# A decoder layer: the first two projection units from unsplit fp32 tiles, with the weight chunks and all engine orders rearranged

**Trace summary.** The page is one execution under the profiler, slowest core; times in us unless marked ns, Lnnn a source line. Parts: engine busy times, 40 slices in busy tenths (PEclk is TensorE's granted clock), DMA queues, the critical chain, the costliest instruction groups (busy, mean ns, idle before and its releaser), DMA issues.

```text
span 187.9 us, 4006 instructions; the slowest of 8 cores (183.0 to 187.9 us)
## 1 busy us (share of the span) xinstructions
PE 168.4 (90%) x1284; PEld 129.6 (69%) x1284; DVE 130.7 (70%) x424; ACT 103.2 (55%) x289; POOL 68.9 (37%) x108
## 2 busy tenths in 40 slices
PE   7587968899999999899999699999899989997791
PEld 2186956789787979787979487886584745663560
DVE  0149987697598545767987783897988767776261
ACT  2327408699676927859349379313346356766100
POOL 8105637655948306720499326040120100002001
PEclk9969999999999999999999999999999999999879
DMA  5896369952670372041102732313002333100101
GB/s 134 197 289 246 76 113 246 189 172 42 163 243 3 70 170 100 2 89 26 56 0 56 144 102 61 88 40 85 1 3 54 99 78 81 36 1 14 46 0 56
DMA packets 17044, 17.24 MB, mean 92 GB/s; under 512 B 1856, under 2 KB 16256, under 8 KB 17024
## 3 DMA queue, kind: packets, MB, share of 16 engines
q1 hardware_dynamic: 17024, 16.98, 36.0%
HBM read 9.08 MB, written 0.52 MB: 51 GB/s over the span
## 4 chain that ended last, share of the span: by engine, by line
PE 49%; DVE 18%; DMA 9%; SPq 8%; POOL 5%; issue 5%; ACT 4%; POOLq 0%; DVEq 0%; ACTq 0%
PE bank L624 7%; PE y_bank L685 5%; SPq L431 5%; PE bank L657 5%; DMA qk_t<-qk_rot 4%; PE bank L669 4%; PE bank L576 4%; DVE wqkv_low L1120 3%; DMA fv<-in_w_qkv 3%; DVE m_max L1211 3%; PE bank L835 3%; SPq L476 3%; PE bank L646 2%; PE bank L634 2%; POOL qk_rot L526 2%
## 5 line engine op out<-in xcount | busy, mean ns | idle before, releaser
L534 POOL TENSOR_SCALAR probs<-probs,row_inv 128x128 f32<-128x128 f32 x64 | 27.7, 451 | 23.2 <-DVE row_inv L1202 23.0
L526 POOL TENSOR_TENSOR qk_rot<-qk_rot,rope_sin 128x512 f32<-128x512 f32 x16 | 23.0, 1437 | 31.8 <-DVE rope_sin L1181 31.8
L921 ACT ACTIVATE probs<-scores,neg_max 128x128 f32<-128x128 f32 x64 | 28.3, 448 | 11.3 <-DVE neg_max L1193 10.6
L1211 DVE TENSOR_REDUCE m_max<-bank 128x2 f32<-128x512 f32 x32 | 20.2, 682 | 4.8 <-PE bank L803 4.8
L1193 DVE CUSTOM_DVE_ANT_0 scores<-bank,mask_s 128x128 f32<-128x128 f32 x64 | 19.1, 351 | 4.6 <-PE bank L646 3.7
L608 PE MATMUL y_bank<-warm_tile 128*128 128x512 bf16 x64 | 19.3, 438 | 1.0 <-POOL warm_tile L511 1.0
L505 POOL TENSOR_SCALAR var_eps<-moments 128x2 f32<-128x2 f32 x6 | 1.3, 222 | 47.2 <-DVE moments L1070 47.0
L1031 ACT ACTIVATE m_probs<-bank 128x512 f32<-128x512 f32 x32 | 16.9, 597 | 2.5 <-PE bank L835 1.2
L624 PE MATMUL bank<-x_t_high,wqkv_high 128*128 128x256 f32 x64 | 14.0, 302 | 3.1 <-DVE x_t_low L1114 2.8
L1180 DVE TENSOR_TENSOR qk_rot<-bank,rope_s 128x512 f32<-128x512 f32 x16 | 10.9, 682 | 8.4 <-PE bank L624 5.7
L933 ACT ACTIVATE probs_t<-bank 128x384 f32<-128x384 f32 x32 | 13.8, 485 | 3.6 <-PE bank L657 3.4
(11 more groups left out here) (210 smaller groups left out, 403.6 us busy)
## 6 DMA issues: line engine op xcount, KB each, us to landing
qk_t<-qk_rot SPq DMA_DIRECT2D x32, 128.0 KB, 2.6
wqkv_high<-wqkv_low SPq DMA_DIRECT2D x24, 64.0 KB, 2.1
v<-in_w_qkv SPq DMA_DIRECT2D x2, 512.0 KB, 9.3
m_probs<-in_w_out SPq DMA_DIRECT2D x1, 1024.0 KB, 8.2
vectors_s<-in_vectors SPq DMA_DIRECT2D x1, 784.5 KB, 7.6
cross_ws<-in_cross_w SPq DMA_DIRECT2D x1, 768.0 KB, 7.0
x_kept<-in_routed_w SPq DMA_DIRECT2D x1, 768.0 KB, 6.6
fk_parts<-wqkv_low SPq DMA_DIRECT2D x12, 64.0 KB, 2.1
```

The lines of the kernel that those rows point to most:

```text
L526: nc.gpsimd.tensor_tensor(tile, tile, rope_sin[n % 2][:, :], ALU.add).then_inc(rot_done, 1)
L534: ins = nc.gpsimd.tensor_scalar(tile, tile, row_inv[:, n % STAT_SLOTS, t:t + 1], 1.0, ALU.mult, ALU.mult)
L921: ins = nc.scalar.activation(probs[:, n % P_SLOTS, lo:hi], scores[:, n % S_SLOTS, lo:hi], ACT.Exp, bias=neg_max[:, at, t:t + 1], scale=-1. ...
L1211: nc.vector.tensor_reduce(m_max[:, quad % 2, at:at + 2], both(ring.bank("m_scores", b, m)), AX.X, ALU.max, negate=True).then_inc(m_max_don ...
```

**Timings so far.**

- time, median of 3: 188.53 us (188.51 to 189.5)
- the profiled execution's own time: 189.72 us
- its span, slowest core: 187.9 us (cores 183.0 to 187.9)
- PE busy: 168.4 us, 90% of the span
- DVE busy: 130.7 us, 70%
- ACT busy: 103.2 us, 55%
- POOL busy: 68.9 us, 37%
- mean granted TensorE clock by core: 0.963 to 0.986
- chain that ended last, by engine: PE 49%, DVE 18%, DMA 9%, SPq 8%, POOL 5%

**Task.**

```python
# x, ctx: (16, 256, 256)
def self_attention(x, W_qkv, W_out):          # W_qkv: (256, 3072)
    q, k, v = split(x @ W_qkv, 3)             # to 16 heads, windows of 128, one window back
    q, k = rotary(q * 64 ** -0.5), rotary(k)
    sim = where(mask, -big, einsum("bhwid,bhwjd->bhwij", q, k))
    out = einsum("bhwij,bhwjd->bhwid", softmax(sim), v)
    return merge_heads(out) @ W_out
x = layernorm(x + self_attention(x, W_qkv, W_out))
x = layernorm(x + cross_attention(x, ctx, ...))
x = layernorm(x + gated_head_attention(x, ...))
```

**Change tried.** In batch 0, the first two units (q and k of group 0) multiply the landed fp32 input by the landed fp32 chunk in plain fp32, 4 products instead of 12, with no wait for a split. Their two chunks are split last of the ten, and batch 1 waits for that split before it uses them. The units, and with them the chunks' loads, come in another order (q and k of group 1 ahead of the first values). The load of the second input waits for the two plain units. All engines get new orders; of the eight `warm` steps five are left, one of them between the first units and four late in the program.

```diff
+RAW_UNITS = 2
...
-UNITS = [("q", 0, 0), ("k", 0, 0), ("v", 0, 0), ("q", 1, 0), ("v", 1, 0), ("k", 1, 0),
-         ("q", 2, 0), ("k", 2, 0), ("v", 0, 1), ("q", 3, 0), ("v", 1, 1), ("k", 3, 0)]
+UNITS = [("q", 0, 0), ("k", 0, 0), ("q", 1, 0), ("k", 1, 0), ("v", 0, 0), ("v", 1, 0), ("q", 2, 0), ("k", 2, 0), ("v", 0, 1), ("v", 1, 1), ("q", 3, 0), ("k", 3, 0)]
...
     "tensor": """
-        warm:0:0 warm:0:1 warm:0:2 warm:0:3 warm:0:4 warm:0:5 warm:0:6 warm:0:7 unit:0:0 unit:0:1 unit:0:2 unit:0:3
-        unit:0:4 unit:0:5 unit:0:6 unit:0:7 scores:0:0 scores:0:1 unit:0:8 unit:0:9 unit:0:10 scores:0:2 turn:0:0
...
+        unit:0:0 unit:0:1 unit:0:2 unit:0:3 warm:0:0 unit:0:4 unit:0:5 unit:0:6 unit:0:7 scores:0:0 scores:0:1
+        unit:0:8 unit:0:10 scores:0:2 turn:0:0 unit:0:9 unit:0:11 turn:0:1 values:0:0 scores:0:3 scores:0:4
...
+        warm_again:0:6 warm:0:1 warm_again:0:7 m_back:0:0 warm_again:0:8 warm_again:0:9 m_values:0:1 m_again:0:4
...
+        m_again:1:6 m_again:1:7 warm_again:0:15 warm_again:0:16 m_back:1:1 m_back:1:2 m_values:1:3 warm:0:2
+        m_back:1:3 hT:1:0 gate_logits:1:0 warm_again:0:17 warm_again:0:18 ffn:1:0 warm_again:0:19 warm_again:0:20
+        warm:0:3 warm_again:0:21 warm:0:4 warm_again:0:22 warm_again:0:23
...
     "vector": """
-        split:0:0 xT:0:0 split:0:1 unit:0:0 split:0:2 split:0:3 unit:0:1 split:0:4 unit:0:3 split:0:5 split:0:6
-        split:0:7 split:0:8 unit:0:5 unit:0:6 mask:0:0 unit:0:7 split:0:9 mask:0:1 norm:0:0 unit:0:9 norm:0:1
...
+        xT:0:0 unit:0:0 split:0:0 unit:0:1 split:0:1 unit:0:2 split:0:2 unit:0:3 split:0:3 split:0:4 split:0:5
+        unit:0:6 mask:0:0 split:0:6 split:0:7 norm:0:0 unit:0:7 mask:0:1 mask:0:2 norm:0:1 unit:0:10 unit:0:11
...
     "scalar": """
-        split:0:0 split:0:1 xT:0:0 split:0:2 split:0:3 split:0:4 split:0:5 split:0:6 split:0:7 unit:0:2 split:0:8
...
+        xT:0:0 split:0:0 split:0:1 split:0:2 split:0:3 unit:0:4 split:0:4 split:0:5 unit:0:5 split:0:6 split:0:7
...
-        chunk_ready = [chunks.index(c) + 1 for c in chunk_of]
+        split_order = chunks[RAW_UNITS:] + chunks[:RAW_UNITS]
+        chunk_ready = [split_order.index(c) + 1 if c in split_order else 0 for c in chunk_of]
...
                     elif name == "xT" and b + 1 < B:
 
                         sp.wait_ge(x_low_done, b + 1)
+                        for raw in range(RAW_UNITS):
+                            sp.wait_ge(*ring.is_ready("unit", b, raw))
                         sp.dma_start(x_in[:, :, :], columns(x_cols, b + 1)).then_inc(x_loaded, 16)
...
                     elif name == "unit":
 
-                        if b == 0:
+                        if b == 0 and i < RAW_UNITS:
+
+                            pe.wait_ge(x_loaded, 16 * (b + 1))
+                            pe.wait_ge(chunk_loaded[chunks.index(chunk_of[i])], 16)
+                            tile, _, _ = chunk(chunk_of[i])
+                            bank = ring.take(pe, *step)
+                            for half in range(2):
+                                for k in range(KC):
+                                    ins = nc.tensor.matmul(bank[:, half * N:(half + 1) * N],
+                                                           tile[:, k, half * P:(half + 1) * P], x_in[:, k, :],
+                                                           start=(k == 0), stop=(k == KC - 1))
+                            ins.then_inc(ring.filled(*step), 1)
+                            continue
+                        if b == 0 or i < RAW_UNITS:
                             pe.wait_ge(split_low, chunk_ready[i])
...
                     elif name == "split":
 
                         tile, high, _ = parts(i)
-                        act.wait_ge(chunk_loaded[min(i, len(chunks))], 16)
+                        loaded = chunks.index(split_order[i]) if i < len(split_order) else len(chunks)
+                        act.wait_ge(chunk_loaded[loaded], 16)
                         nc.scalar.activation(high, tile, ACT.Copy).then_inc(split_high, 1)
```

More of the change, by code:

```diff
@@ L84 @@
     "tensor": """
-        warm:0:0 warm:0:1 warm:0:2 warm:0:3 warm:0:4 warm:0:5 warm:0:6 warm:0:7 unit:0:0 unit:0:1 unit:0:2 unit:0:3
-        unit:0:4 unit:0:5 unit:0:6 unit:0:7 scores:0:0 scores:0:1 unit:0:8 unit:0:9 unit:0:10 scores:0:2 turn:0:0
-        unit:0:11 turn:0:1 scores:0:3 scores:0:4 scores:0:5 values:0:0 values:0:1 turn:0:2 unit:1:0 unit:1:1
-        turn:0:3 unit:1:2 y:0:0 y:0:1 values:0:2 values:0:3 scores:0:6 scores:0:7 turn:0:4 unit:1:3 turn:0:5 y:0:2
-        unit:1:4 unit:1:5 y:0:3 values:0:4 values:0:5 scores:1:0 y:0:4 turn:0:6 turn:0:7 unit:1:6 y:0:5 xv:0:0
@@ L90 @@
[L90 to L104, removed]
@@ L105 @@
-        m_back:1:2 m_values:1:3 m_back:1:3 hT:1:0 warm_again:0:16 gate_logits:1:0 warm_again:0:17 ffn:1:0
-        warm_again:0:18 warm_again:0:19 warm_again:0:20 warm_again:0:21 warm_again:0:22 warm_again:0:23
+        unit:0:0 unit:0:1 unit:0:2 unit:0:3 warm:0:0 unit:0:4 unit:0:5 unit:0:6 unit:0:7 scores:0:0 scores:0:1
+        unit:0:8 unit:0:10 scores:0:2 turn:0:0 unit:0:9 unit:0:11 turn:0:1 values:0:0 scores:0:3 scores:0:4
+        scores:0:5 values:0:1 turn:0:2 unit:1:2 unit:1:0 unit:1:1 unit:1:3 turn:0:3 unit:1:4 y:0:0 y:0:1 values:0:2
@@ new lines @@
+        values:0:3 scores:0:6 turn:0:4 unit:1:5 turn:0:5 y:0:2 y:0:3 scores:0:7 scores:1:0 scores:1:1 values:0:4
+        values:0:5 turn:0:6 xv:0:0 fold_bias:0:0 unit:1:6 turn:0:7 brow:0:0 scores:1:2 values:0:6 values:0:7 y:0:4
+        unit:1:7 unit:1:8 turn:1:0 y:0:5 unit:1:10 fold:0:0 y:0:6 y:0:7 turn:1:1 scores:1:3 scores:1:4 values:1:0
+        unit:1:9 g:0:0 x1T:0:0 turn:1:2 unit:1:11 cross_scores:0:0 scores:1:5 values:1:1 values:1:2 cross_turn:0:0
+        turn:1:3 y:1:0 cross_values:0:0 scores:1:6 scores:1:7 values:1:3 turn:1:4 y:1:1 x2T:0:0 y:1:2 turn:1:5
@@ new lines @@
+        brow:1:0 fq:0:0 fk:0:0 y:1:3 turn:1:6 turn:1:7 fkT:0:0 values:1:4 values:1:5 fv:0:0 values:1:6 values:1:7
+        y:1:4 y:1:5 fqT:0:0 y:1:6 y:1:7 g:1:0 x1T:1:0 xv:1:0 m_scores:0:0 cross_scores:1:0 m_scores:0:1
+        warm_again:0:0 m_scores:0:2 m_scores:0:3 warm_again:0:1 cross_turn:1:0 warm_again:0:2 m_turn:0:0
+        warm_again:0:3 cross_values:1:0 m_turn:0:1 m_again:0:0 warm_again:0:4 x2T:1:0 m_scores:0:4 m_again:0:1
+        m_scores:0:5 warm_again:0:5 fq:1:0 fk:1:0 m_turn:0:2 m_again:0:2 m_values:0:0 fkT:1:0 m_again:0:3
@@ new lines @@
+        warm_again:0:6 warm:0:1 warm_again:0:7 m_back:0:0 warm_again:0:8 warm_again:0:9 m_values:0:1 m_again:0:4
+        m_scores:0:6 fqT:1:0 m_again:0:5 m_back:0:1 m_scores:0:7 warm_again:0:10 fv:1:0 m_turn:0:3 warm_again:0:11
+        m_values:0:2 m_scores:1:0 m_scores:1:1 m_again:0:6 m_again:0:7 m_back:0:2 warm_again:0:12 warm_again:0:13
+        m_turn:1:0 m_scores:1:2 m_scores:1:3 m_values:0:3 m_scores:1:4 m_again:1:0 m_back:0:3 warm_again:0:14
+        m_turn:1:1 m_again:1:1 m_scores:1:5 hT:0:0 m_values:1:0 m_turn:1:2 m_scores:1:6 m_again:1:2 m_again:1:3
@@ L107 @@
+        gate_logits:0:0 m_scores:1:7 m_again:1:4 m_values:1:1 m_again:1:5 m_turn:1:3 m_back:1:0 ffn:0:0 m_values:1:2
+        m_again:1:6 m_again:1:7 warm_again:0:15 warm_again:0:16 m_back:1:1 m_back:1:2 m_values:1:3 warm:0:2
+        m_back:1:3 hT:1:0 gate_logits:1:0 warm_again:0:17 warm_again:0:18 ffn:1:0 warm_again:0:19 warm_again:0:20
+        warm:0:3 warm_again:0:21 warm:0:4 warm_again:0:22 warm_again:0:23
     """,
     "vector": """
-        split:0:0 xT:0:0 split:0:1 unit:0:0 split:0:2 split:0:3 unit:0:1 split:0:4 unit:0:3 split:0:5 split:0:6
@@ new lines @@
+        unit:0:6 mask:0:0 split:0:6 split:0:7 norm:0:0 unit:0:7 mask:0:1 mask:0:2 norm:0:1 unit:0:10 unit:0:11
+        norm:0:2 xT:1:0 mask:0:3 values:0:0 split:0:8 mask:0:4 split:0:9 mask:0:5 norm:0:3 values:0:1 unit:1:0
+        unit:1:1 split_out:0:0 unit:1:2 norm:0:4 soft:0:0 norm:0:5 unit:1:3 values:0:2 values:0:3 mask:0:6
+        center:0:0 split_out:0:1 norm:0:6 mask:0:7 mask:1:0 norm:0:7 mask:1:1 split:0:10 values:0:4 fold_bias:0:0
+        norm:1:0 values:0:5 split:0:11 xv:0:0 unit:1:6 mask:1:2 unit:1:7 values:0:6 values:0:7 norm:1:1 unit:1:10
@@ new lines @@
+        norm:1:2 soft:0:1 z1:0:0 mask:1:3 rowb:0:0 mask:1:4 values:1:0 soft:0:2 norm:1:3 unit:1:11 cross_scores:0:0
+        norm:1:4 norm1:0:0 mask:1:5 split:0:12 values:1:1 cross_norm:0:0 values:1:2 norm:1:5 z2:0:0 mask:1:6
+        mask:1:7 values:1:3 norm:1:6 x2T:0:0 norm2:0:0 norm:1:7 fq:0:0 fk:0:0 squares:0:0 newton:0:0 fkT:0:0
+        newton:0:1 values:1:4 newton:0:2 values:1:5 fv:0:0 scaled:0:0 values:1:6 values:1:7 fqT:0:0 z1:1:0 norm1:1:0
+        rowb:1:0 m_max:0:0 xv:1:0 cross_scores:1:0 m_max:0:1 cross_norm:1:0 m_max:0:2 m_max:0:3 z2:1:0 x2T:1:0
@@ L124 @@
+        m_max:0:4 m_max:0:5 norm2:1:0 fq:1:0 fk:1:0 squares:1:0 newton:1:0 fkT:1:0 newton:1:1 newton:1:2 scaled:1:0
+        m_back:0:0 m_max:0:6 fqT:1:0 m_max:0:7 m_back:0:1 fv:1:0 m_max:1:0 m_max:1:1 m_back:0:2 m_max:1:2 m_max:1:3
```

(34 more changed lines are left out.)

**Estimate beforehand.** The prediction took TensorE as the limit after a head that waits for data. Gains of 5.0 and 1.2 us, less about 2 and 1 us, gave net 3.2: 188.5 - 3.2 = 185.3 us, range 182.3 to 188.6.

**Effect.** Slower: a run takes 0.68% more time than it did.

The changed kernel takes 190.05 us (median of 9 runs, 189.23 at the lowest), against 188.7 us for the kernel before (9 runs): a ratio of 1.0068, 95% interval 1.004 to 1.0095. It is slower by 0.7%. The medians in this document include a few disturbed runs, the ratios leave them out.

A forecast was written before the change was run, and what follows sets the result against it.

The forecast's parts named there:

- what the late stages pass on: Batch 1 and the last stage, with new orders and four more dummy steps, pass on only part: 1 us taken back.
- The saving on TensorE: In batch 0's head, 8 plain products (1.73 us) replace 24 split ones (2.92 us): 1.2 us less on TensorE.
- The earlier start: Head of batch 0: the first unit starts once its chunk and the input land, 5.0 us earlier at best.
- took 2 us off: Head: about 2 us taken back for the later second chunk, rotation table, third chunk and the clock.
- The rival that was named: Head stays at the lower clock: 72 products before first scores cost about 8 us more, about 190.5 us; slower 0.14.

**Why the prediction was wrong.**

The prediction was 185.3 us, a gain of 3.2; the kernel became slower by 0.7%, from 188.7 to 190.05.

**The main cause.** In the new order of GpSimd, two fills of 1.80 us that prepare tiles for batch 1 stand directly behind the step that gives the first norm of batch 1 (the layer norm behind its self-attention) its deviation. VectorE's normalization, a scalar operation (TENSOR_SCALAR in the profile) set free by that same step, meets them on every core and takes 3.5 us instead of 0.4 for its first half. With these two fills moved to a stretch in which VectorE has no scalar operation, and nothing else changed, the kernel went from a ratio of 1.0068 to 0.9861 against the kernel before, about 3.9 us by these ratios (2.6 to 5.2 with their intervals; the two medians, 190.05 and 188.24 us, come from separate comparisons). The fills put behind the same step in the kernel before made that one slower by 2.4% (193.89 us beside 189.29).

The Trainium skill, on its page "SBUF — State Buffer", section "Who interferes with whom", states that GpSimd and VectorE share a pair of SBUF ports under an exclusive lock, that the `tensor_scalar` of VectorE can take a mode that needs the pair while `tensor_reduce` on trn2 never does, and that an operation with two inputs in SBUF contends only with a GpSimd operation that reads SBUF. The traces agree on who waits: beside fills, which only write, the scalar operations waited for up to 3.6 us, while in the run with the fills moved in the kernel before, the TENSOR_TENSOR just ahead of the held operation kept its 0.15 us beside the same fills, and the reductions from PSUM their 0.64 us each. On how long, they differ, and the measurement decides: by that section of the Trainium skill the one that comes second waits for the whole instruction of the other; here it waited for two or three fills in a row. That the held operations ran in that mode is not shown by any row.

**The step that failed: what the late stages pass on.** The prediction took 1 us off for all that the new orders of batch 1 and of the last stage might lose, without looking at what meets what in them. The lead was there: batch 1 reached the sum ahead of its first layer norm at 115.15 us instead of 120.75 (medians of the cores), though a part of these 5.6 us is work that the new order puts behind this point. The next stage, up to the sum ahead of the second norm, took 17.4 us instead of 10.9 and gave all of it back. The fills' hold on VectorE is 3.1 us of these 6.5 (3.51 instead of 0.4 on one half of the norm). Behind it, TensorE was busy for 1.86 of 5 us on the slowest core and then ran at a granted clock of 0.72; with the fills out of the way the clock there was 1.00 on every core and the stage took 13.1 us. So the fills account for 4.3 of the 6.5 us. Of the 2.2 that stay, a third fill and a copy hold the same norm (1.46 us instead of 0.4 for its first half); with these moved too, 0.5 us of the stage came back. The other 1.7 us were not taken apart.

**The saving on TensorE, a term with the wrong sign.** The prediction set 8 plain products (1.73 us) against the 24 split products of two units (2.92 us) and took 1.2 us as saved. But a plain product shows as two records in the trace: the first plain unit, 4 products in the program, has 8 records on TensorE in the changed kernel. The 1.73 us are the price of one unit, not of two: two plain units cost 3.46 us at that rate, 0.5 us more than the split ones. In the head they took more, 3.75 and 2.05 us: the first unit's records followed each other at 0.44 us, half the pace of the 0.22 us in the 1.73 us row, although the profile gives a granted clock of 1.00 for that stretch.

**The earlier start, right in kind and too large.** The prediction began with 5.0 us at best. TensorE's first product came 4.2 us earlier (6.02 instead of 10.22) and the first scores 3.0 us (23.26 instead of 26.22), since the first rotation waited 4.92 us for its table and the third chunk was split only at 11.30, as the prediction named when it took 2 us off. Its worth at the end is 2.0 us, priced in the changed kernel with the two fills put ahead of the deviation step: with the first two units split again there, and their chunks split first, it took 191.31 us instead of 189.32. With the fills moved to the free stretch the gain over the kernel before is 1.39%, 2.6 us of 188.7, near the 3.2 of the prediction; as one of its terms had the wrong sign, that nearness is in part luck.

**The rival that was named did not happen.** A head that stays at the lower clock was to cost 8 us, reckoned for 72 split products; 48 of these stay split after the change. The granted clock between 10.2 and 15.7 us was 1.00, against 0.70 in the kernel before, though the dummy products had left the head. Only the plain units ran slowly, the first at half the pace, which by the records (8 at 0.44 us instead of 0.22) is about 1.8 us of TensorE's time.

**What to carry to other kernels.**

A fill or a copy on GpSimd that no one waits for soon can still have a price on the path, as here, where it stood beside VectorE's scalar operations: read both engines' timelines side by side before it is moved, and look for an operation whose longest run is many times its shortest. When such a step is moved, its new place has to be read for the same meeting, or the cost only moves along, as it did here once. A lead at the head can be lost far behind it: follow one tile through both traces to see at which stage, and count the work still to come at each point, since a new order shifts the points themselves.

**What the runs showed of the hardware that was not expected.**

- The hold on VectorE's scalar operations beside GpSimd's fills does not go with the size of the operation held: two elements per partition (0.16 us alone) took 3.57 us beside the fills, 32 elements of int32 (0.18 us alone) took 3.51.
- It does not end with the fill that was running: the operation came free only when all fills in a row had ended, two in the changed kernel (until 124 us), three in the kernel before with its fills moved (until 126.4 us).
- A plain fp32 product of 128x128 by 128x256 is shown as two records of about 0.22 us each at full clock (8 records in 1.73 us for a unit of 4 products), against 0.12 us for one fp32r product, so that three fp32r products in place of one plain product cost 0.36 against 0.43 us.
- With the two fills behind the deviation step, in the changed kernel and in the kernel before, TensorE's granted clock fell below 1.00 on all eight cores between 125 and 135 us, after it had idled; with the fills elsewhere it stayed at 1.00 on all of them.
